# Two attention stages of an audio tower: how the copies of the turned heads out of PSUM are shared between ScalarE and VectorE

## The diff under test

The table that says which engine copies which head is changed from heads 0, 2 and 3 for ScalarE and head 1 for VectorE to heads 0 and 2 for ScalarE and heads 1 and 3 for VectorE. The choice of the channel in the matmul loop follows the table. The two channels keep their PSUM buffers: two for ScalarE's heads, one for VectorE's.

```diff
-        STACK_OF = [(0, 2, 3), (1,)]
+        STACK_OF = [(0, 2), (1, 3)]
 
         def pe_stack(pe, tag, nt, project):
...
                 for n in range(NH):
-                    C = SP[n == STACK_OF[1][0]]
+                    C = SP[n in STACK_OF[1]]
                     ps, w = C.put()
                     if w > 0:
                         pe.wait_ge(C.free, w)
```

## The computation

```python
def _L0_ffn_ref(x, ...):                       # f0: one key, four sets of queries (ne = 4)
    sx = jnp.einsum('bsh,ndh->bnsd', x, hl_w) + hl_b[None, :, None, :]
    q = jnp.einsum('bnsd,neod->bneso', sx, wq)
    k = jnp.einsum('bnsd,nod->bnso', sx, wk)
    v = jnp.einsum('bnsd,nod->bnso', sx, wv)
    ...
    scores = jnp.einsum('bnesd,bntd->bnest', q, k) * d ** 0.5 + causal
    att = jax.nn.softmax(scores, axis=-1)
    qkv = jnp.einsum('bnest,bntd->bnesd', att, v)
...
def _L1_ffn_ref(x, ...):                       # f1: one key, one set of queries
    ...
    q = q * cos + _rotate_half(q) * sin
    k = k * cos + _rotate_half(k) * sin
    ...
    scores = jnp.einsum('bhtd,bhsd->bhts', q, k) / jnp.sqrt(jnp.float32(HD))
```

## The kernel as it stood

| | before |
|---|---|
| time, median of 3 (us) | 3532.18 |
| lowest, highest (us) | 3518.55, 3544.89 |
| profiled execution, its own time (us) | 3539.11 |
| profiled execution, span (us) | 3537.0 |
| mean granted TensorE clock | 0.896 |
| PE busy | 3050.0 us, 86% |
| DVE busy | 1972.4 us, 56% |
| ACT busy | 1164.9 us, 33% |
| POOL busy | 591.2 us, 17% |

### Its profile

One profiled execution on the slowest core, in us unless ns is written; L12 is line 12 of the kernel. 1 busy time (PEld: TensorE's weight loads), 2 busy tenths in 40 slices (PEclk: granted clock), 3 DMA queues, 4 the chain that ended last, 5 costly groups with the idle time before them and its releaser, 6 DMA issues.

```text
span 3537.0 us, 60107 instructions
## 1 busy us (share of the span) xinstructions
PE 3050.0 (86%) x25084; PEld 2085.6 (59%) x25084; DVE 1972.4 (56%) x3380; ACT 1164.9 (33%) x1832; POOL 591.2 (17%) x327
## 2 busy tenths in 40 slices
PE   7888578879889889889989988998999888888888
PEld 4555245656656556666467557646756465565756
DVE  5666882472473463454455355444635857767486
ACT  3333215325324324233022113302212535445353
POOL 3222710000000000000500230050023413324042
PEclk9989769869879779699989998997999999999999
DMA  3000010000000000000000000000000000000000
GB/s 128 5 4 0 0 47 3 2 2 1 1 2 2 1 2 2 1 1 1 0 2 1 1 1 1 1 0 2 1 1 1 1 4 1 1 4 1 4 1 3
DMA packets 11106, 21.10 MB, mean 6 GB/s; under 512 B 9449, under 2 KB 9689, under 8 KB 9945
## 3 DMA queue, kind: packets, MB, share of 16 engines
q1 hardware_dynamic: 10840, 17.29, 1.3%
HBM read 16.17 MB, written 0.76 MB: 5 GB/s over the span
## 4 chain that ended last, share of the span: by engine, by line
PE 31%; DVE 29%; issue 11%; DVEq 9%; PEld 9%; ACT 6%; PEldq 2%; ACTq 1%; DMA 1%; POOL 1%; SPq 0%; POOLq 0%
DVE mx L853 6%; PE psum L353 6%; PE psum L373 4%; DVEq L1947 4%; DVE SCB L1948 4%; PE psum L795 3%; PE psum L810 3%; PEld psum L353 3%; PEld psum L1717 2%; PEld psum L1716 2%; DVE SCB L611 2%; DVEq L610 2%; PE psum L392 2%; ACT FB L380 2%; PE psum L364 1%
## 5 line engine op out<-in xcount | busy, mean ns | idle before, releaser
L353 PE MATMUL psum<-identb 128*128 128x128 bf16 x13344 | 861.3, 231 | 45.3 <-issue 16.8
L353 PEld LDWEIGHTS psum<-identb 128*128 128x128 bf16 x13344 | 837.2, 105 | 85.2 <-issue 53.0
L1780 POOL TENSOR_TENSOR FB<-FB 124x2048 f32<-124x2048 f32 (+4 forms) x60 | 111.6, 1860 | 2011.8 <-DVEq L1766 2005.0
L1907 POOL TENSOR_TENSOR SCB<-SCB,FB 128x744 f32<-128x744 f32 x128 | 225.9, 1765 | 560.8 <-DVE SCB L1948 544.0
L339 ACT ACT_TABLE_LOAD x120 | 154.0, 1283 | 445.6 <-SPq L2188 440.8
L853 DVE TENSOR_REDUCE mx<-psum 124x2 f32<-124x248 f32 (+2 forms) x360 | 244.3, 754 | 15.5 <-PE psum L765 15.3
L840 ACT ACTIVATE SCB<-psum 124x744 f32<-124x744 f32 x360 | 212.6, 653 | 92.0 <-PE psum L798 78.0
L762 PE MATMUL psum<-FB 96*124 96x124 bf16 (+2 forms) x720 | 200.1, 384 | 38.3 <-DVE mx L853 27.3
L1948 DVE TENSOR_TENSOR_SCAN SCB<-SCB,psum 128x743 f32<-128x743 f32 x128 | 217.8, 1701 | 10.2 <-POOL SCB L1907 1.0
L373 PE MATMUL psum<-FB,weights 64*128 64x372 f32 (+5 forms) x432 | 184.7, 574 | 38.2 <-ACTq L382 19.9
L1833 PE MATMUL psum<-SCB,weights 128*128 128x372 f32 x512 | 191.0, 496 | 15.1 <-POOL SCB L1907 15.1
(11 more groups left out here) (376 smaller groups left out, 4815.2 us busy)
## 6 DMA issues: line engine op xcount, KB each, us to landing
weights<-pack_dram SPq DMA_DIRECT2D x3, 1497.0 KB, 18.0
tree_w<-selectors_dram SPq DMA_DIRECT2D x1, 2048.0 KB, 10.5
tree_w<-w2s_dram SPq DMA_DIRECT2D x1, 2048.0 KB
tree_w<-w2s_dram SPq DMA_DIRECT2D x1, 2032.0 KB
tree_w<-ups_dram SPq DMA_DIRECT2D x1, 1920.0 KB, 11.6
vtok<-x_dram SPq DMA_DIRECT2D x8, 186.0 KB
tree_w<-selectors_dram SPq DMA_DIRECT2D x1, 960.0 KB, 6.1
weights<-pack_dram SPq DMA_DIRECT2D x1, 790.0 KB, 4.2
```

Source lines behind the costliest of these rows:

```text
L353: pe.matmul(PS[:, bank, 384:512], identb[:, :], identb[:, :], start=True, stop=True)
L1907: pool.tensor_tensor(RC[k % 2], RS[k % 2], CS[k % 2], ALU.mult).then_inc(S(f"a3{dn}_read"), 1)
```

## On the chip

Run time went up by 1.2%.

With the change the kernel takes 3574.41 us (median of 4 runs, 3564.66 to 3604.88) against 3531.93 us (4 runs, 3518.55 to 3544.89): ratio 1.0115, 95% interval 1.0079 to 1.0152. By the ratio it is slower by about 41 us, twice the forecast 20 us. Ratios leave out slow executions, here one of the 12 of the kernel with the buffers swapped (4921.46 us at a granted clock of 0.579).

What follows compares the result with a forecast made beforehand. The end of each stage was taken to be on the path, as the scores wait for both engines. 4 x 3.0 us (f0) + 4 x 2.0 us (f1) = 20 us slower, to 3552 us, 8 times in 10 within 3534 to 3570.

Steps and rivals of the forecast that it cites:

- The cause: VectorE's heads share one PSUM buffer: head 3 can't be turned until VectorE copies head 1, after the next set's parts.
- The end of a stage of f0: From the start of the last parts to the end of the last copy: 9.85 us against 7.6, 2.3 us more.
- The rounds of f0: Steady round 6.76 us before, 6.4 to 6.5 after, at best 0.3 us shorter; last parts start about 0.7 us later.
- The first iteration of f0: Counted like the other three stages of f0: 3.0 us more.
- The f0 term: Four stages of f0, each 3.0 us longer: 2.3 us at the end and the late start of the last parts.
- Four times 2.0 us for f1: Four stages of f1: copies and 0.50 us matmuls in a row last 5.2 us, ending about 2.0 us later each.
- Nothing outside the stages: The sum of 20 us has only the eight stages' terms, and none for the rest of the kernel.
- The way named as the strongest to be slower: Longer matmul gaps keep TensorE's clock low into the scores: another 3 us per stage, 3576 us; slower by over 1%: 0.13.

## Looking back

### Why the prediction was wrong

The forecast was 20 us slower, 12 from f0 and 8 from f1, within 3534 to 3570 us. Measured were 3574.41 us, about 41 us slower (ratio 1.0115), and in a second measurement 39 us (1.0111), or 30 us by its two medians. The main cause of the loss is the single PSUM buffer that VectorE's two heads go through: with two buffers for VectorE and one for ScalarE, and the same two and two copies, the kernel took 1.0005 times the time of before (0.9982 to 1.0028). Below, a stage is the time from the first split into parts on VectorE to the first score matmul; f0 has four such stages with five sets each, f1 four with two sets each. A round is the time from the parts of one set to the parts of the next.

**The cause: right.** The forecast held that the heads of VectorE would go one by one through the single buffer, because head 3 can't be turned before head 1 has been copied and VectorE copies head 1 only behind the parts of the next set. Besides the kernel with the buffers swapped, this is shown by one in which VectorE had 28 more operations of 0.92 us but only one head to copy: it took 1.0005 times the time of before again (0.9981 to 1.0029). TensorE's waits ahead of the turning matmuls were 50.7 us before, 82.6 us with the change and 51.5 us with the buffers swapped.

**The end of a stage of f0: right.** From the start of the last parts to the end of the last copy 9.85 us were forecast against 7.6 us before; it took 10.15 us.

**The rounds of f0: mis-sized, and this is the first step that failed.** The forecast took a steady round of 6.76 us before and made it at best 0.3 us shorter, so that the last parts would begin 0.7 us late. But 6.76 us is the last round. In the third stage the rounds before took 3.7, 5.3, 5.0 and 6.8 us, and VectorE's idle time ahead of the parts was 0.6 and 0.3 us in the middle ones, not 2.12 us. With the change three rounds take 6.5 us each, so the middle ones became 1.2 and 1.5 us longer. The last parts began 2.4 us late in this stage, 2.2 us in the fourth and 3.1 us in the first. Only in the second, whose third round before took 6.75 us too, did they begin 0.6 us late as forecast. In that stage an early projection on TensorE took 2.84 us at the low clock (1.2 GHz), where it took 1.51 us at the full clock (2.4 GHz) in the third and fourth, and in the second to fourth of another profile of the same kernel. With the change a round goes through VectorE's parts and two copies with one turning between them, and the projection is no longer in it. A stage took 33.4 us at a mean clock of 0.60 and 33.5 us at 0.50. So the change costs 3.2 us in the second stage and 4.8 and 5.0 us in the others, against 3.0 us forecast.

**The first iteration of f0: an error the other way.** Its stage became 5.8 us longer, but the first matmul behind the attention's row DMA comes 121.3 us after the stage's start, against 121.1 us before, as that DMA seems to stand behind the load of the tree weights. It was forecast to cost 3.0 us like the others and costs nothing in the end. The f0 term is thus 13 to 15 us and not 12: that it is near is luck, as two errors nearly cancel.

**Four times 2.0 us for f1: a little small.** The stages became 2.2 to 2.9 us longer, 9.5 us in sum. The gaps counted as 0.50 us of matmuls were 0.60 us, the last one 0.91 us, with TensorE at the low clock again.

**Nothing outside the stages: the step that failed by most.** The stages give 23 to 25 us of the loss, which would have been inside the range. The forecast put the rest of the program at nothing. But the three stretches from the end of a stage of f1 to the start of the next took 904 to 908 us in the three profiles with the change in f1, against 891 to 898 us in the five without it, 11 us more by the means. From 130 to 170 us behind the stage the granted clock was 0.79 in all six stretches of the changed kernel, and in one of six of the kernel before, where it was 0.96 to 1.00 in the other five; with the change in f1 alone it was 0.96, 0.80 and 0.91. So the time went to TensorE's clock behind f1 at least in part, and what makes the clock fall there stays open. With these 11 us the loss comes to 34 to 36 us, against 39 and 41 us by the ratios and 30 us by the medians of the second measurement. It fits the change in f1 alone, which cost 17 us (6 to 27) with 10.6 us in its stages. The change in f0 alone cost 25 us (15 to 35) with 13 to 15 us in its stages, and the other 10 us stay open. All that lies outside the stages, behind the attention of each, took 2369.9 us in its profile, but also 2341.3 and 2359.4 us in two executions of the kernel before and 2356.7 and 2354.3 us in two of the whole change: that spread is wider than what is looked for.

**The way named as the strongest to be slower:** the low clock was to last into the scores and to cost 3 us in each stage. In the scores it didn't: from the first score matmul to the end of VectorE's maxima it took 49.7 us in f0 (second iteration) and 13.5 us in f1 (last iteration), both before and after. There was a loss to the clock all the same, but it was seen only behind f1, 130 us and more after the stage.

### What to carry to other kernels

Before work is moved to an engine with idle time, look at the buffers that it comes through: one buffer for two items, whose consumer does something else between them, makes producer and consumer take turns, and idle time on the engine doesn't help. Here VectorE was idle 44% of the time, and took 28 added operations of 0.92 us that went through no buffer at no cost that could be measured. When the split of the copies is changed, the buffers have to be split anew: here the same two and two copies cost 1.1% with one buffer for VectorE, and nothing that could be measured with two for VectorE and one for ScalarE. The Trainium skill has the same in short in "Perfetto Trace Analysis", section "Matmuls": independent matmul groups should rotate through different PSUM banks so that the evacuation of one overlaps the matmuls of the next; the runs here agree: TensorE waited 69.0 us for VectorE's copies with one buffer of two banks and 2.5 us with two.

A term that is multiplied by the number of iterations wants more than one iteration read. Here the stages of one loop differed by 1.8 us with the clock, the rounds of one stage by up to 3 us, and the first stage hid its loss behind a DMA.

### What the runs showed of the hardware that was not expected

The same matmuls, in the same place of the program, ran at the full clock in most executions of a stage and at half clock in others: four projection matmuls of the kernel before took 1.51 us in five of the six stages of f0 behind the first, in two profiles, and 2.84 us in the sixth. Outside the stages two executions of one unchanged kernel differed by 18 us.

In the first iteration, while GpSimd was busy with its large operations, a VectorE cast that takes 0.55 us elsewhere lasted 8.45 us. Two of these lines of the kernel before, the second from the next set without GpSimd's work:

```profile
443.15 8.45 DVE L735 CAST SCB<-SCB 128x744 bf16<-128x744 f32 x1
...
455.60 0.55 DVE L735 CAST SCB<-SCB 128x744 bf16<-128x744 f32 x1
```

VectorE was busy 50.8 us in that stage and 21.9 us in the third, which accounts for its 56.6 us in place of 28.5. That GpSimd's work is the cause is inferred from the overlap in time: its operation began at 442.83 us and ended at 451.19 us. No run here took it away.
